# Eight of twelve blank 512-column matmuls in a graph kernel's opening replaced by six rounds of four fp32 matmuls over 32 rows each

## The chip, the cores and the metric

One Trainium2 chip, all eight of its cores, which run the same program on different graphs and don't talk to each other. The time is the device time in microseconds of the slowest core. The median of three runs of the kernel before is 319.88 us (319.25 to 320.23).

## The reference, cut to what matters

Sixteen graphs of 512 nodes with 384 features; each core has two.

```python
# stage 0: attention with 12 heads of 32, masked and shifted by the adjacency
q, k, v = (split_heads(x @ W + b) for W, b in ((Wq, bq), (Wk, bk), (Wv, bv)))
scores = where(adj > 0, q @ k.T / sqrt(32) + beta * adj, -9e15)
x = layernorm(x + softmax(scores) @ v)
# stage 1: two graph layers
for l in range(2):
    u = (triangles of h @ (h @ W_left[l].T).T and h @ (h @ W_right[l].T).T) / sqrt(384)
    a = exp(u) * adj
    h = relu(layer_norm((a / a.sum()) @ (h @ W_lin[l].T + b_lin[l])))
x = layernorm(x + h)
```

## The kernel before, in words

Every engine has its own program, written out by hand; semaphores join them. Nothing is scheduled by a tool, so the order of an engine's work is the order of the code.

Where full precision is needed, an operand is split into a high part of type fp32r and a low part that holds the rest, and a product is three matmuls (high by high, high by low, low by high) for each of three chunks of 128 features. fp32r operands go through TensorE in one record each. Some matmuls take plain fp32 operands instead: `times_v` (L519), whose stationary tile is 32 columns wide, so that the four heads `j` of a group write the partitions `j*32` to `j*32+31` of one bank, and the corner tiles of the layers' scores (L705), with 128 columns. Each plain fp32 matmul leaves two records in the trace.

The opening, on which the change bears, runs so:

- SyncE loads the first 128 columns of Wq, the three chunks of the transposed features `x_raw`, the first columns of Wk, then the adjacency and the rest.
- VectorE clears `q_stack[1][:, 0, :]` (L1396) and raises `blank_ready`. TensorE waits for it and runs `keep_busy(12)`: twelve matmuls of these zeros (96 rows, 128 x 512), all into bank `ps_t[0]`. Nothing reads what they write.
- `project_qk` (L471) then makes group 0 of q. Its first three matmuls need one chunk of x each, as ScalarE has turned it into fp32r (`x_hi`, L825). Five more blanks stand between the first and the second of them, three between the second and the third. Six more matmuls follow, three with the low part of the weights (`wq_lo`, L1101 of VectorE) and three with the low part of x (`x_lo_dve`, L1106 of VectorE), then nine for k.
- Each finished projection is split by ScalarE and VectorE (L833, L1117), spread over four stacks by eight matmuls (L740, L741) and copied; then the 96 score tiles of the attention begin (L496, with the transposes of L503 and the products of L519 between them).

Groups 1 to 5 of q, k and all of v are projected between the tiles. After the attention come four layer slots (L661, L686, L712, L730); the last context product, L730 from `vals_last`, ends TensorE's work, and the last normalisations follow.

The lines from which the prediction's steps can be followed:

```python
for h in range(DC):                        # project_qk, group 0
    if G == 0 and part == 0:
        if h and w is w_q:
            keep_busy((5, 3)[h - 1])
        pe.wait_ge(x_hi, h + 1)
```

Of the kernel before, what the change touches and what calls it, by code (L numbers as in the profile page):

```python
# [28 lines left out]
P = 128  # L29
HD = D // H  # L30
# [41 lines left out]
def gnn_kernel(nc, x, xT, adj, adjT, Wq, bq, Wk, bk, Wv, bv, beta, WT_left, WT_right, WT_lin, b_lin, ln_a, ln_b,  # L72
               ln_a0, ln_b0, out):
    with ExitStack() as ctx:
        build(nc, ctx, x, xT, adj, adjT, Wq, bq, Wk, bk, Wv, bv, beta, WT_left, WT_right, WT_lin, b_lin, ln_a, ln_b,
              ln_a0, ln_b0, out)


def build(nc, ctx, x, xT, adj, adjT, Wq, bq, Wk, bk, Wv, bv, beta, WT_left, WT_right, WT_lin, b_lin, ln_a, ln_b,
# [4 lines left out]
    def sem(name):  # L84
        return ctx.enter_context(nc.semaphore(name))
# [96 lines left out]
    ps_s, ps_t, ps_o, ps_w = banks[0:3], banks[3:5], banks[5], banks[6:8]  # L182
# [25 lines left out]
    q_done, k_done, v_done = sem("q_done"), sem("k_done"), sem("v_done")  # L208
    q_hi, q_lo, k_hi, k_lo, v_out = sem("q_hi"), sem("q_lo"), sem("k_hi"), sem("k_lo"), sem("v_out")
    placed_act = sem("placed_act")  # L210
    blank_ready = sem("blank_ready")
    picks_clear, picks_ready, pick_done = sem("picks_clear"), sem("picks_ready"), sem("pick_done")
    picked_act, picked_dve = sem("picked_act"), sem("picked_dve")
# [247 lines left out]
    def _(pe):  # L461
# [282 lines left out]
        def keep_busy(count):  # L744

            for _ in range(count):
                nc.tensor.matmul(ps_t[0][:, :], q_stack[1][:, 0, 0:P], q_stack[1][:, 0, :], start=True, stop=True)

        pe.wait_ge(blank_ready, 1)
        keep_busy(12)  # L750
        for w, hi, lo, to, done in ((w_q, wq_hi, wq_lo, ps_w[0], q_done), (w_k, wk_hi, wk_lo, ps_w[1], k_done)):
            pe.wait_ge(hi, 1)
            project_qk(0, w, to, 0, order=(0, 2, 1))
# [343 lines left out]
    def _(dve):  # L1097
# [296 lines left out]
                                                ALU.subtract, ALU.mult).then_inc(out_dve, 1)  # L1394

        nc.vector.memset(q_stack[1][:, 0, :].bitcast(F32), 0.0).then_inc(blank_ready, 1)  # L1396
        nc.vector.memset(half[:, :], 0.5)
        nc.vector.memset(half_neg[:, :], -0.5).then_inc(consts, 1)
        first_lo(w_q, stage1, slice(0, P), SCALE, wq_hi, wq_lo)
# [368 lines left out]
```

## Time and profile before

| | |
|---|---|
| median of three runs | 319.88 us |
| time of the profiled execution | 318.07 us |
| its span, slowest core (core 5) | 316.3 us |
| spans of the eight cores | 314.7 to 316.3 us |
| TensorE busy | 303.1 us, 96% |
| VectorE, ScalarE, GpSimd busy | 229.8, 198.9, 111.6 us |

The span runs from a core's first instruction to its last; 1.8 us of the profiled execution's time lie outside it. The rows further down are of this one execution, of core 5 unless a row's group names another. A row of the timeline merges like instructions that follow each other, and gives the start of the first and the time to the end of the last.

### The profile page before, as it was taken

To read this page: it belongs to the slowest core of one execution; us is meant where nothing else is said; L and a number is where in the kernel's file an instruction comes from. 1 tells how busy PE (TensorE), PEld (TensorE's weight loads), DVE (VectorE), ACT (ScalarE), POOL (GpSimd) and SP (SyncE) were. 2 spreads that over 40 slices of the span, in tenths; PEclk is the share of its full clock that TensorE was granted. 3 is DMA by queue.
4 is the path that set the end of the run, shared out by engine and by line. 5 is a ranking of instruction groups with operands and counts; after the bars stand their busy time and mean duration, and the time that the engine had idled before them with its cause. 6 is when DMAs were issued, how large, how long until landed. Compare 5 with 4: busy or idle time off the path is not lost.

```text
span 316.3 us, 5775 instructions; the slowest of 8 cores (314.7 to 316.3 us)
## 1 busy us (share of the span) xinstructions
PE 303.1 (96%) x1981; PEld 256.5 (81%) x1981; DVE 229.8 (73%) x572; ACT 198.9 (63%) x430; POOL 111.6 (35%) x123
## 2 busy tenths in 40 slices
PE   8989999999999998999999999999999999999990
PEld 6669867877787766777788988999899998899990
DVE  1699676987978898785657783566966569559886
ACT  3577897888978999698841844048440185234565
POOL 6199259950000750019040117900027000255045
PEclk9999999999999999999999999999999999999997
DMA  6923775796432239200009400200000000000014
GB/s 139 270 74 86 179 206 121 189 254 136 103 83 49 68 85 261 107 1 1 3 6 234 152 2 0 53 24 0 4 0 0 2 0 0 2 0 1 2 50 149
DMA packets 17916, 24.49 MB, mean 77 GB/s; under 512 B 3296, under 2 KB 11104, under 8 KB 17888
## 3 DMA queue, kind: packets, MB, share of 16 engines
q1 hardware_dynamic: 17312, 24.03, 29.2%
q8 instruction: 16, 0.26, 0.3%
q10 hardware_dynamic: 576, 0.10, 0.2%
q14 instruction: 12, 0.10, 0.1%
HBM read 14.95 MB, written 1.57 MB: 52 GB/s over the span
## 4 chain that ended last, share of the span: by engine, by line
PE 83%; ACT 4%; DVE 4%; issue 4%; DMA 2%; POOL 2%; SPq 0%; POOLq 0%; DVEq 0%; ACTq 0%
PE bank L661 16%; PE bank L712 12%; PE bank L503 10%; PE bank L730 10%; PE bank L686 8%; PE bank L471 7%; PE bank L519 6%; PE bank L496 5%; PE bank L478 3%; DMA x_raw<-in_xT 2%; ACT sm L852 2%; PE bank L705 2%; DVE sm L1139 1%; PE bank L637 1%; ACT pT L860 1%
## 5 line engine op out<-in xcount | busy, mean ns | idle before, releaser
L852 ACT ACTIVATE sm<-sm,least 128x512 f32<-128x512 f32 x96 | 69.5, 724 | 10.4 <-DVE least L1139 9.8
L1139 DVE CUSTOM_DVE_ANT_0 sm<-bank,bias 128x512 f32<-128x512 f32 x96 | 64.5, 683 | 10.1 <-PE bank L496 9.1
L503 PEld LDWEIGHTS bank<-ident,sm 128*128 128x128 f32 x384 | 46.0, 140 | 16.3 <-issue 5.4
L503 PE MATMUL bank<-ident,sm 128*128 128x128 f32 x384 | 58.3, 274 | 0.9 <-ACT pT L860 0.3
L496 PE MATMUL bank<-k_stack,q_stack 96*128 96x512 f32 x96 | 40.9, 426 | 0.0
L1148 DVE COPY pT<-bank 128x512 f32<-128x512 f32 x41 | 28.1, 686 | 9.2 <-PE bank L503 9.1
L860 ACT COPY pT<-bank 128x512 f32<-128x512 f32 x48 | 27.7, 577 | 10.0 <-PE bank L503 9.8
L471 PE MATMUL bank<-xs,weights 128*128 128x512 f32 x108 | 32.0, 411 | 1.6 <-DVE weights L1101 0.8
L661 PE MATMUL bank<-xs,weights 128*128 128x512 f32 x108 | 29.5, 407 | 0.1
L730 PE MATMUL bank<-vals,e_part 128*128 128x386 f32 x144 | 25.9, 339 | 0.0
L730 PEld LDWEIGHTS bank<-vals,e_part 128*128 128x128 f32 x144 | 25.5, 189 | 0.2
L661 PE MATMUL bank<-hT,weights 128*128 128x512 f32 x108 | 25.1, 392 | 0.0
L661 PEld LDWEIGHTS bank<-hT,weights 128*128 128x128 f32 x108 | 20.0, 188 | 4.3
L471 PEld LDWEIGHTS bank<-xs,weights 128*128 128x128 f32 x108 | 18.7, 189 | 5.6 <-ACT xs L825 1.6
L519 PE MATMUL bank<-pT,v 128*32 128x256 f32 x384 | 23.2, 382 | 0.0
L901 ACT CAST vals<-bank 128x384 fp32r<-128x384 f32 x12 | 5.8, 482 | 25.8 <-PE bank L686 13.5
L661 PEld LDWEIGHTS bank<-xs,weights 128*128 128x128 f32 x108 | 18.8, 189 | 3.3 <-DVE xs L1213 0.3
L496 PEld LDWEIGHTS bank<-k_stack,q_stack 96*128 96x128 f32 x96 | 18.1, 189 | 2.0
L519 PEld LDWEIGHTS bank<-pT,v 128*32 128x32 f32 x384 | 11.2, 109 | 9.8 <-issue 2.6
L1624 POOL TENSOR_TENSOR m_ends<-m_left 128x384 f32<-128x384 f32 x4 | 4.1, 1016 | 42.1 <-DVE m_right L1219 42.1
L911 ACT ACTIVATE e_row<-e_row 128x512 f32<-128x512 f32 x16 | 10.1, 633 | 13.2 <-DVE e_row L1248 13.2
L1602 POOL TENSOR_TENSOR weights<-stage,weights 128x1152 fp32r<-128x1152 f32 x3 | 8.0, 2675 | 29.2 <-ACT weights L878 29.2
(184 smaller groups left out, 616.9 us busy)
## 6 DMA issues: line engine op xcount, KB each, us to landing
q_stack<-q_hi_part SPq DMA_DIRECT2D x40, 64.0 KB, 2.0
k_stack<-k_hi_part SPq DMA_DIRECT2D x40, 64.0 KB, 2.4
aT<-in_adjT SPq DMA_DIRECT2D x2, 1024.0 KB, 8.2
x_raw<-in_xT SPq DMA_DIRECT2D x6, 256.0 KB, 5.9
y<-in_x SPq DMA_DIRECT2D x2, 768.0 KB, 8.9
q_stack<-q_lo_part SPq DMA_DIRECT2D x20, 64.0 KB, 2.2
bias<-in_adj SPq DMA_DIRECT2D x1, 1024.0 KB, 8.5
k_stack<-k_lo_part SPq DMA_DIRECT2D x16, 64.0 KB, 2.0
```

What stands on the lines that cost most here:

```text
L471: last = nc.tensor.matmul(to[:, :], w[:, s, h, c * P:(c + 1) * P], xs[:, t, h, :], start=(part == order[0] and h == 0), stop=(part == orde ...
L496: nc.tensor.matmul(ps_s[T % 3][:, :], q_stack[G % 3][:, j, n * P:(n + 1) * P], k_stack[G % 3][:, j, :], start=True, stop=True).then_inc(s_ ...
L503: last = nc.tensor.transpose(ps_t[T % 2][:, m * P:(m + 1) * P], sm[:, T % RING, m * P:(m + 1) * P], ident[:, :])
L519: last = nc.tensor.matmul(ps_o[j * HD:(j + 1) * HD, 2 * h * P:(2 * h + 2) * P].rearrange("p (a q) -> p a q", a=2), v_sb[group_graph(G)][:, ...
L661: last = nc.tensor.matmul(ps_p[bank(k, r)][:, :], w[:, s, h, c * P:(c + 1) * P], hT[k % 2][:, t, h, :], start=(part == 0 and h == 0), stop ...
L686: last = nc.tensor.matmul(value_bank(k, n)[:, 0:D], hT[k % 2][:, s, h, n * P:(n + 1) * P], w[:, t, h, :], start=(n_mm == 1), stop=(n_mm == ...
L712: last = nc.tensor.matmul(to[:, lo:hi], m[:, s, h, t * P:(t + 1) * P], hT[k % 2][:, q, h, lo:hi], start=(n_mm == 1), stop=(n_mm == 9))
L730: last = nc.tensor.matmul(to[:, 0:HW], e_rows[:, s, t, n * P:(n + 1) * P], values[:, q, t, :], start=(n_mm == 1), stop=(n_mm == 3 * NT))
L852: nc.scalar.activation(tile, tile, ACT.Exp, bias=least[:, T % RING:T % RING + 1], scale=-1.0, accum_out=sums[G % 2][:, n, j:j + 1]).then_i ...
L860: nc.scalar.copy(pT[:, phase_buffer(T), j, :, :], ps_t[1][:, :].rearrange("p (m q) -> p m q", m=NT)).then_inc(pt_odd, 1)
L1139: nc.vector.tensor_tensor_reduce(out=sm[:, T % RING, :], in0=ps_s[T % 3][:, :], in1=bias[u][:, t // HG, :], scale=1.0, scalar=BIG, op0=ALU ...
L1148: nc.vector.tensor_copy(pT[:, phase_buffer(T), j, :, :], ps_t[0][:, :].rearrange("p (m q) -> p m q", m=NT)).then_inc(pt_even, 1)
```

## The change

Eight of the twelve opening blanks go. In their place come 24 matmuls in six rounds of four. A round takes rows 0 to 31, 32 to 63, 64 to 95 and 96 to 127 of the first buffer of the tile `sm`, of type plain fp32, both as the stationary operand (32 x 128) and as the moving one (32 x 512), and writes four banks in turn: `ps_t[0]`, `ps_t[1]`, `ps_s[0]`, `ps_s[1]`. VectorE clears this buffer ahead of two small constants and raises a new semaphore, `rows_blank`, for which TensorE waits between the four blanks that stay and the new rounds. The blanks between the first matmuls of the q projection stay as they are. Nothing reads what the new matmuls write, and the first real writer of each bank comes later in TensorE's own order.

```diff
+    rows_blank = sem('rows_blank')
...
         pe.wait_ge(blank_ready, 1)
-        keep_busy(12)
+        keep_busy(4)
+        pe.wait_ge(rows_blank, 1)
+        for _ in range(6):
+            for j, to in enumerate((ps_t[0], ps_t[1], ps_s[0], ps_s[1])):
+                rows = slice(j * HD, (j + 1) * HD)
+                nc.tensor.matmul(to[:, :], sm[rows, 0, 0:P], sm[rows, 0, :], start=True, stop=True)
...
         nc.vector.memset(q_stack[1][:, 0, :].bitcast(F32), 0.0).then_inc(blank_ready, 1)
+        nc.vector.memset(sm[:, 0, :], 0.0).then_inc(rows_blank, 1)
         nc.vector.memset(half[:, :], 0.5)
```

TensorE's program, from its first instruction to the end of group 0's projections; `q_stack` and `sm` are the cleared tiles, `xs,weights` the real operands. Before:

```order
L747 MATMUL bank<-q_stack 128x512 x12
L471 MATMUL bank<-xs,weights 128x512
L747 MATMUL bank<-q_stack 128x512 x5
L471 MATMUL bank<-xs,weights 128x512
L747 MATMUL bank<-q_stack 128x512 x3
L471 MATMUL bank<-xs,weights 128x512 x16
```

And now:

```order
L748 MATMUL bank<-q_stack 128x512 x4
L756 MATMUL bank<-sm 128x512 x24
L472 MATMUL bank<-xs,weights 128x512
L748 MATMUL bank<-q_stack 128x512 x5
L472 MATMUL bank<-xs,weights 128x512
L748 MATMUL bank<-q_stack 128x512 x3
L472 MATMUL bank<-xs,weights 128x512 x16
```

Ahead of the first real matmul stand 28 instead of 12; behind it nothing moved. VectorE's program in the same place, before:

```order
L1396 MEMSET q_stack 96x512
L1397 MEMSET half 128x4
L1398 MEMSET half_neg 128x4
L1101 SCALAR_TENSOR_TENSOR weights<-stage,weights 128x3x128
```

And now:

```order
L1402 MEMSET q_stack 96x512
L1403 MEMSET sm 128x512
L1404 MEMSET half 128x4
L1405 MEMSET half_neg 128x4
L1107 SCALAR_TENSOR_TENSOR weights<-stage,weights 128x3x128
```

One clearing of 128 x 512 stands in second place, ahead of the two constants and of the low part of the first weights.

## Rows read from the trace of the kernel before

**Rows 1.** The page, part 1: busy time, share of the span, instructions.

```profile
PE 303.1 (96%) x1981; PEld 256.5 (81%) x1981; DVE 229.8 (73%) x572; ACT 198.9 (63%) x430; POOL 111.6 (35%) x123
```

**Rows 2.** Waits of PE, core 5, 10 to 308 us: total, times, longest.

```profile
PE bank L471 <- DVE weights L1101: 0.8, 1, 0.8
```

**Rows 3.** Core 4, two lines: ns min/median/max, first and last start us.

```profile
L519 PE MATMUL bank<-pT,v x384: 379/379/404, 39.9 to 164.5; 128*32 128x256 f32 x192
L730 PE MATMUL bank<-vals_last,e_part_last x48: 333/338/342, 298.2 to 306.4; 128*128 128x386 f32 x48
```

**Rows 4.** The same two lines on core 5.

```profile
L519 PE MATMUL bank<-pT,v x384: 379/379/403, 41.5 to 166.2; 128*32 128x256 f32 x192
L730 PE MATMUL bank<-vals_last,e_part_last x48: 333/338/342, 299.7 to 308.0; 128*128 128x386 f32 x48
```

**Rows 5.** Spans of four of the cores.

```profile
core 1: 315.0 us, clock 0.995
core 4: 314.7 us, clock 0.995
core 5: 316.3 us, clock 0.995
core 6: 315.2 us, clock 0.994
```

**Rows 6.** Timeline of PE, core 5, opening: start, time, what [idle before].

```profile
1.50 4.99 PE L747 MATMUL bank<-q_stack 96*128 96x512 f32 x12 [1.50 <-DVE q_stack L1396]
6.33 0.40 PE L471 MATMUL bank<-xs,weights 128*128 128x512 f32 x1
6.57 1.31 PE L747 MATMUL bank<-q_stack 96*128 96x512 f32 x5
8.55 0.50 PE L471 MATMUL bank<-xs,weights 128*128 128x512 f32 x1 [0.67 <-ACT xs L825]
8.88 0.87 PE L747 MATMUL bank<-q_stack 96*128 96x512 f32 x3
9.80 4.20 PE L471 MATMUL bank<-xs,weights 128*128 128x512 f32 x16
```

**Rows 7.** The same of core 1.

```profile
1.50 5.49 PE L747 MATMUL bank<-q_stack 96*128 96x512 f32 x12 [1.50 <-DVE q_stack L1396]
6.79 0.68 PE L471 MATMUL bank<-xs,weights 128*128 128x512 f32 x1
7.27 1.73 PE L747 MATMUL bank<-q_stack 96*128 96x512 f32 x5
8.84 0.40 PE L471 MATMUL bank<-xs,weights 128*128 128x512 f32 x1
...
9.77 2.91 PE L471 MATMUL bank<-xs,weights 128*128 128x512 f32 x12
```

**Rows 8.** Core 6: a stretch at 5 us alone, and the third real matmul.

```profile
4.66 1.48 PE L747 MATMUL bank<-q_stack 96*128 96x512 f32 x3
...
9.59 3.81 PE L471 MATMUL bank<-xs,weights 128*128 128x512 f32 x16
```

**Rows 9.** A stretch of core 5: busy of engines, then clock, DMA share, GB/s.

```profile
1.50:6.50 5.00, 5.00 (x13) 3.99 (x14) 0.69 (x1) 2.43 (x3) 4.14 (x12) 1.00 0.75 155
```

**Rows 10.** Timeline of PE, core 5: plain fp32 matmuls.

```profile
41.46 1.93 PE L519 MATMUL bank<-pT,v 128*32 128x256 f32 x32
...
168.59 0.83 PE L705 MATMUL bank<-h_ends,m_ends 128*128 128x128 f32 x6
```

**Rows 11.** Weight loads of the same two lines: ns min/median/max.

```profile
L519 PEld LDWEIGHTS bank<-pT,v x384: 106/110/110, 41.5 to 165.9; 128*32 128x32 f32 x192
L705 PEld LDWEIGHTS bank<-h_ends,m_ends x48: 187/192/192, 168.5 to 292.5; 128*128 128x128 f32 x48
```

**Rows 12.** Timeline of DVE, core 5, opening.

```profile
0.96 0.48 DVE L1396 MEMSET q_stack<- 96x512 f32 x1 [0.96 <-PEq L1761]
...
4.15 0.69 DVE L1101 SCALAR_TENSOR_TENSOR weights<-stage,weights 128x384 fp32r<-128x384 f32 x1 [2.68 <-ACT weights L920]
...
9.04 1.88 DVE L1106 TENSOR_TENSOR xs<-x_raw,xs 128x512 fp32r<-128x512 f32 x3
```

## The prediction

> **What bounds the kernel now.** I read the page first: TensorE is busy 303.1 of 316.3 us [rows 1]. Its list of waits after 10 us on the slowest core is short; the largest is a single wait of 0.8 us [rows 2]. So TensorE's queue is the bound from the opening to its last matmul, and what matters is whether lateness in the opening lasts to the end. Two cores answer that. On core 4 the first attention product starts at 39.9 us and the last context product at 306.4; on core 5 at 41.5 and 308.0 [rows 3, 4]. Core 5 is 1.6 us late at 40 us and still 1.6 us late at 308, and its span is 1.6 us longer (316.3 against 314.7 [rows 5]). Nothing in between gives anything back, so the opening is priced one to one.
>
> The opening is read from the timeline. Twelve blanks start at 1.50 us. Core 6's stretch at 5 us holds three in 1.48 us: less the 0.63 us of the last one's own record, two steps of 0.427 us, which is 512 columns at 1.2 GHz [rows 8]. On core 5 the five blanks from 6.57 us take 1.31 us, four steps of 0.23 us [rows 6], close to 512 columns at 2.4 GHz. The column of the granted clock reads 1.00 over the slow stretch too [rows 9], so here the level is to be taken from the steps. When it rises differs by core. Core 1's first real matmul starts at 6.79 us, after twelve slow steps, and the next six steps take 8.84 - 6.79 = 2.05 us: three slow and three fast, so its clock rose at about 8.1 us [rows 7]. Core 5's came 0.46 us earlier, at 6.33, which is 0.46 / (0.427 - 0.233) = 2.4 fast steps, so it rose at about 5.8 us [rows 6].
>
> What is late in the opening? On core 5 both: TensorE waits 0.67 us for a chunk of x [rows 6]. On core 1 the third real matmul starts at 9.77 us straight behind its blanks [rows 7], and on core 6 at 9.59 [rows 8]. There TensorE's queue is full from 1.50 us on, and anything added ahead of the third real matmul delays all that follows.
>
> **The change part by part.** *Eight blanks go.* Each held TensorE one step: 0.43 us slow or 0.23 fast.
>
> *24 matmuls come.* No row of before has a matmul over 32 rows, so I take the nearest ones. Three corner matmuls of L705 (plain fp32, 128 columns, two records each) have six records in 0.83 us; less a last record of 0.27, five steps of 0.11 [rows 10]. One takes 0.22 us alone for 128 columns, so with 512 columns 0.87 us at the fast clock. L519's matmuls are plain fp32 too, 256 columns, sixteen of them in 32 records. Alone they would take 16 x 0.44 = 7.0 us. They take 1.93 us, less a last record of 0.38 and with one step of 0.22 added, 1.77 us [rows 10]: the four 32-wide strips run beside each other, 0.11 us per matmul. That overlap is of column strips; the change uses row strips, each with a bank of its own. From below the bound is the same full overlap, 0.87 us a round (0.216 per matmul; 0.43 at the slow clock); from above no overlap at all, 0.87 a matmul. I take full overlap, since L519 is the nearest row: same type, same four strips. So 24 new matmuls cost as much as 24 blanks, and the change adds the equal of 16 steps.
>
> *How many at which clock.* I keep the rise where each core had it. The four blanks end near 3.4 us. Core 5: until 5.8 us 5.6 of the 24 pass at 0.427; the other 18.4 at 0.216 take 4.0, to 9.8 us. Then the first real matmul, five blanks, the second, three blanks: ten steps of 0.233, and the third starts at 12.1 us instead of 9.80. Core 1: until 8.1 us 11 pass, the other 13 take 2.8, to 10.9; the third starts at 13.2 instead of 9.77, 3.5 us later. Core 6, which rose a little earlier, comes to 13.1 instead of 9.59, also 3.5.
>
> *What is hidden.* On core 5 the 16 real matmuls from the third on took 4.20 us against 3.81 on core 6 [rows 6, 8], since they waited 0.4 us for x, whose low parts were ready at 10.92 (9.04 + 1.88 [rows 12]). That wait ends, so core 5 is late by 2.3 - 0.4 = 1.9 us. Cores 1 and 6 had none to give. With their own spans [rows 5]: core 5 316.3 + 1.9 = 318.2, core 1 315.0 + 3.5 = 318.5, core 4, taken to be like core 6, 314.7 + 3.5 = 318.2, core 6 315.2 + 3.5 = 318.7. The slowest goes from 316.3 to 318.7 us: **+2.4 us**. The eight cores draw together, since the fixed queue now hides most of their different waits for x.
>
> *The clearing of sm and the new wait.* `q_stack`'s takes 0.48 us [rows 12]; the new one ends near 2.0 us. TensorE reaches the wait at 3.4 us, so it costs nothing; VectorE was idle 2.68 us before its next work at 4.15 [rows 12], which hides it there. Without that cover it would cost 0.5 us. Behind the wait on TensorE stands everything, but the wait is over by then. The four banks are first really written after group 0's projections, later in the same queue. No DMA is issued, moved or passed.
>
> Sum: the profiled execution's 318.07 us becomes 320.5. The three runs' median is 1.8 us above that execution; I add the same 2.4 to it: 319.88 + 2.4 = 322.3. I can't see where those 1.8 us lie. If they are later arrivals of x, part of the added work hides behind them, and I shade the forecast to **322.1 us**.
>
> **Rivals.** *A. The strips overlap, but not wholly.* A round has eight weight loads of 128 columns. L705's last 0.19 us each, where L519's 32-column ones last 0.11 [rows 11]. If loads go one after the other at 0.19, a fast round takes 1.5 us, not 0.87; the slow rounds (1.71) cover them. About 13 of core 1's 24 matmuls run fast, 3.3 rounds: +2.1 us, 324.2. Against it: L705's own step with a load in it is 0.11, and eight of these are 0.88. The Trainium skill, page "TensorE: Matmul & The Clock Gate", section on packing small matmuls, measures 3.07 times, not 4, for four row strips of 512 columns. An estimate by that page would put a fast round at 1.13 us and the time near 324.
>
> *B. The clock does not rise during the new matmuls.* Before, it rose behind 4.3 to 6.6 us of 96-row matmuls in one array; 32-row strips of fp32 may not count alike. Then 24 take 10.2 us, to 13.6, and the ten steps 2.3 to 4.3 more: the third real matmul at 16.0 to 17.9, on core 6 6.4 to 8.3 late, 5.3 to 7.2 on the slowest: 325 to 327, and to 330 if the 16 real ones are slow too. If instead each matmul's second record holds back the next strip (two steps for one), core 6's rounds last till about 16.1 us and the time is about 327.6. L519's 1.77 us, with the same two records, speaks against the latter.
>
> *C. No overlap.* Until 8.1 us 2.7 matmuls of 1.71 pass, the rest take 18.6: about +18, 338 us; with the clock low throughout, about 358.
>
> *D. Hidden behind x.* In the timed runs the slowest core waits for x 1.5 to 2.4 us longer than core 5 did here. The third real matmul could then start at 12 us before too, and the change costs 0 to 0.9: 319.9 to 320.8. For it: the 1.8 us between this execution and the median, and core 5's 0.67 us wait. Against: cores 1 and 6 had their third matmul at 9.77 and 9.59 with a full queue [rows 7, 8].
>
> *E. Faster.* One mechanism: in the timed runs the slowest core's clock rises much later than in this trace, and four strips at once bring it forward. Each step moved from slow to fast gives 0.19 us, and the added work costs at least 16 x 0.216 = 3.5 us on a full queue, so it decides only where more than 18 steps would move; 23 give 318.9. The cores read above are fast by 8.1 us, after 10 to 15 slow steps. Little speaks for it.
>
> **How the numbers follow.** Forecast 0.57 (321.0 to 323.4); A 0.12 (323.4 to 325); B 0.10 (325 to 330); C 0.03; D 0.12; E 0.06. A measurement of this kernel can tell about 0.3%, 0.96 us: faster is below 318.9 (E, 0.06), same up to 320.8 (D and the low edge of the forecast, 0.14), slower the rest, 0.80. The range 320.2 to 327.0 leaves out E, C, a third of D and half of B, together under 0.2.
>
> **What would show it.** After: L748 x4 from 1.50 us, then L756 with 48 records in twelve groups of four, 0.85 us a group slow and 0.43 fast; their end at 9.5 to 11.1 us; no wait of TensorE for x; the third L472 at 11.8 to 13.3 us; its lateness against before found again in the first L519 and the last L730, 1.9 to 3.5 us. Spans closer together than 1.6 us. The forecast falls if a group takes more than 0.43 us at the fast clock, if the steps are still slow after 8.5 us, or if the last L730 is less late than the third L472.

## The result and the profile after

| | before | after |
|---|---|---|
| median, runs on the same chip | 319.56 us (318.74 to 320.23, 4) | 321.64 us (321.28 to 321.89, 4) |
| ratio | | 1.0075, interval 1.0046 to 1.0105 |
| time of the profiled execution | 318.07 us | 321.48 us |
| spans of the cores | 314.7 to 316.3 us | 318.0 to 319.7 us |

The kernel is 2.1 us slower between the medians, inside the range and near the 322.1 us forecast. A second set of twelve executions, beside 33 of the kernel before, gave 321.55 us, ratio 1.0052 (1.0026 to 1.0078). The two profiled executions lie 3.4 us apart, more than the medians, and both numbers need explaining. Executions in which a whole die ran at a low clock are in no ratio or count of this text.

TensorE's totals in the page of the changed kernel, to be held against [rows 1]:

```profile
PE 306.6 (96%) x2021; PEld 257.1 (80%) x2021; DVE 230.7 (72%) x573; ACT 198.3 (62%) x430; POOL 111.6 (35%) x123
```

That is 3.5 us more busy time and 40 more records (eight blanks less, 48 records of the strips more), slowest core against slowest core. The opening on core 5, by the timeline of PE, against [rows 6]:

```profile
1.50 2.07 PE L748 MATMUL bank<-q_stack 96*128 96x512 f32 x4 [1.50 <-DVE q_stack L1402]
3.51 7.12 PE L756 MATMUL bank<-sm 32*128 32x512 f32 x48
10.56 0.50 PE L472 MATMUL bank<-xs,weights 128*128 128x512 f32 x1
10.90 1.32 PE L748 MATMUL bank<-q_stack 96*128 96x512 f32 x5
12.06 0.40 PE L472 MATMUL bank<-xs,weights 128*128 128x512 f32 x1
12.29 0.86 PE L748 MATMUL bank<-q_stack 96*128 96x512 f32 x3
13.00 1.30 PE L472 MATMUL bank<-xs,weights 128*128 128x512 f32 x5
```

The third real matmul starts at 13.00 us, not 9.80, and no row waits for x any more. Over the eight cores it starts at 12.61 to 13.55 us; forecast was 11.8 to 13.3. The clock of TensorE rose at 6.2 to 8.1 us on the eight cores, as before (5.4 to 8.1). Two stretches of core 6 show the price of the strips, one at each clock:

```profile
3.51 2.94 PE L756 MATMUL bank<-sm 32*128 32x512 f32 x12
...
9.03 1.03 PE L756 MATMUL bank<-sm 32*128 32x512 f32 x8
```

The first row holds three groups of four records, of which the first group starts 1.01 us ahead of the second and the second 0.85 us ahead of the third; the second row holds two groups at the fast clock, 1.03 less the last record's 0.59, so 0.43 us apart. That is 0.85 slow and 0.43 fast, as predicted, and all four strips start within 0.02 us of each other.

The lateness stays on most cores, as [rows 3, 4] said it would. Core 6, before and then after, with its first attention product and its last context product:

```profile
L519 PE MATMUL bank<-pT,v x384: 379/379/404, 40.2 to 164.9; 128*32 128x256 f32 x192
L730 PE MATMUL bank<-vals_last,e_part_last x48: 333/338/342, 298.5 to 306.8; 128*128 128x386 f32 x48
```

```profile
L520 PE MATMUL bank<-pT,v x384: 379/379/404, 44.5 to 169.6; 128*32 128x256 f32 x192
...
L731 PE MATMUL bank<-vals_last,e_part_last x48: 333/338/342, 303.2 to 311.4; 128*128 128x386 f32 x48
```

Over the eight cores the last context product is 2.1 to 4.6 us late; forecast was 1.9 to 3.5. Core 5 is the exception that gives something back: 3.2 us late at its third real matmul, 2.0 at the first attention product and 2.1 at the last context product.

What the forecast did not have is in the waits of PE on core 6, which is now the slowest (15 to 25 us, total, times, longest):

```profile
PE bank L741 <- DVE k_lo_part L1123: 1.3, 1, 1.3
```

Before, core 6 waited 0.3 us there. (`k_lo_part` is the low part of k, which VectorE makes.) Two timelines of core 6 after, VectorE and then GpSimd, show why:

```profile
15.52 0.75 DVE L1123 SCALAR_TENSOR_TENSOR q_lo_part<-bank,bq_col,q_hi_part 128x512 fp32r<-128x512 f32 x1 [4.56 <-ACT q_hi_part L839]
16.19 0.42 DVE L1203 TENSOR_SCALAR oT<-bias 128x512 f32<-128x512 f32 x1
16.52 0.83 DVE L1204 TENSOR_SCALAR bias<-bias,beta_neg 128x512 f32<-128x512 f32 x1
17.38 1.67 DVE L1211 TENSOR_TENSOR bias<-bias,oT 128x512 f32<-128x512 f32 x1
18.98 0.74 DVE L1123 SCALAR_TENSOR_TENSOR k_lo_part<-bank,bk_col,k_hi_part 128x512 fp32r<-128x512 f32 x1
```

```profile
13.32 1.95 POOL L1588 TENSOR_SCALAR bias_t<-bias 128x512 f32<-128x512 f32 x1 [7.37 <-DMA bias<-in_adj]
15.37 1.70 POOL L1590 TENSOR_SCALAR bias<-bias,beta_neg 128x512 f32<-128x512 f32 x1
17.15 1.35 POOL L1593 TENSOR_TENSOR bias<-bias,bias_t 128x512 f32<-128x512 f32 x1
```

VectorE builds the first tile of the mask bias between the low parts of q and of k. GpSimd builds the second tile at a time that the arrival of the adjacency sets, not TensorE. VectorE's work moved 3.2 us later, GpSimd's did not move with it, and so on this core the addition of L1211 met GpSimd's addition of L1593 and took 1.67 us. In the trace before, the same one took this on the same core, while GpSimd was in its first operation on the tile (L1581, 12.94 to 15.17 us) and not in its addition:

```profile
14.15 0.69 DVE L1205 TENSOR_TENSOR bias<-bias,oT 128x512 f32<-128x512 f32 x1
```

After, it ended 0.55 us behind GpSimd's. L1204 is longer too, 0.83 us where it takes 0.48 with GpSimd idle. Together the two are 1.3 us too long, and 1.3 us is the wait.

### The profile page after: what moved, and what is told of

Same layout as the page of the kernel before. It is cut to its first block, busy times and chain, and to the rows that moved or that the text cites. A ratio compares the mean times of both kernels' runs of the same rounds, so it can differ in the third digit from the quotient of the medians.

```text
span 319.7 us, 5856 instructions; the slowest of 8 cores (318.0 to 319.7 us)
## 1 busy us (share of the span) xinstructions
PE 306.6 (96%) x2021; PEld 257.1 (80%) x2021; DVE 230.7 (72%) x573; ACT 198.3 (62%) x430; POOL 111.6 (35%) x123
## 4 chain that ended last, share of the span: by engine, by line
PE 79%; ACT 5%; DVE 5%; issue 4%; DMA 3%; SPq 2%; POOL 2%; DVEq 0%; POOLq 0%; ACTq 0%
PE bank L662 16%; PE bank L713 12%; PE bank L731 10%; PE bank L504 8%; PE bank L687 8%; PE bank L472 6%; PE bank L520 5%; PE bank L497 4%; PE bank L479 3%; DMA q_stack<-q_lo_part 3%; PE bank L756 2%; SPq L389 2%; ACT sm L858 2%; PE bank L706 2%; PE bank L638 1%
## 5 line engine op out<-in xcount | busy, mean ns | idle before, releaser
L1145 DVE CUSTOM_DVE_ANT_0 sm<-bank,bias 128x512 f32<-128x512 f32 x96 | 64.5, 683 | 10.4 <-PE bank L497 9.4
L472 PE MATMUL bank<-xs,weights 128*128 128x512 f32 x108 | 31.6, 408 | 0.0
L907 ACT CAST vals<-bank 128x384 fp32r<-128x384 f32 x12 | 5.8, 482 | 25.8 <-PE bank L687 13.5
L472 PEld LDWEIGHTS bank<-xs,weights 128*128 128x128 f32 x108 | 18.9, 189 | 3.5 <-issue 0.8
L858 ACT ACTIVATION_READ_ACCUMULATOR sm<-sm,least 128x1 f32 x96 | 18.4, 192 | 0.0
L917 ACT ACTIVATE e_row<-e_row 128x512 f32<-128x512 f32 x16 | 10.1, 633 | 13.2 <-DVE e_row L1254 13.2
```

The lines of the kernel that those rows point to most:

```text
L472: last = nc.tensor.matmul(to[:, :], w[:, s, h, c * P:(c + 1) * P], xs[:, t, h, :], start=(part == order[0] and h == 0), stop=(part == orde ...
L858: nc.scalar.activation(tile, tile, ACT.Exp, bias=least[:, T % RING:T % RING + 1], scale=-1.0, accum_out=sums[G % 2][:, n, j:j + 1]).then_i ...
L1145: nc.vector.tensor_tensor_reduce(out=sm[:, T % RING, :], in0=ps_s[T % 3][:, :], in1=bias[u][:, t // HG, :], scale=1.0, scalar=BIG, op0=ALU ...
```

## The experiments

All ran interleaved with the kernel before, twelve executions of each kernel (five of the one without overlap). Where a trace is read, it is of one execution.

**The count alone, without strips.** In the kernel before:

```diff
-        keep_busy(12)
+        keep_busy(28)
```

> The kernel before with 28 plain blanks in place of 12: no strips, no fp32, no clearing of sm, no other banks. Theory (number of steps alone): the third real matmul at 12.5 to 13.6 us as in the changed kernel, ratio to before 1.006 to 1.010. Rival (the strips, their banks or the clearing carry part of the loss): 1.003 or less.

Measured: 321.70 us, ratio 1.0051 (1.0026 to 1.0076); the changed kernel on the same chip 321.55 and 1.0052. The opening on core 5, timeline of PE:

```profile
1.50 9.68 PE L747 MATMUL bank<-q_stack 96*128 96x512 f32 x28 [1.50 <-DVE q_stack L1396]
11.03 0.40 PE L471 MATMUL bank<-xs,weights 128*128 128x512 f32 x1
```

The third real matmul starts at 12.1 to 13.6 us over the cores. The ratio lies under the 1.006 to 1.010 expected; the kernel before was often slow on this chip, which is taken up below. What decides is the changed kernel beside it, 0.15 us away. Plain blanks in equal number give the same time, so the type, the strips, the banks and the clearing carry none of the loss that these runs can tell; the number of steps carries it.

**Fewer rounds.** In the changed kernel:

```diff
-        for _ in range(6):
+        for _ in range(2):
```

> Two rounds of four instead of six, all else of the change kept. Theory (a strip matmul costs one blank step, and what counts is the number of steps ahead of the third real matmul): 4 blanks and 8 strip matmuls are the 12 steps of before, plus about 0.2 us that the first round lost in the changed kernel (its second group began 1.01 us after the first, not 0.85). Third real matmul at 9.5 to 10.4 us, time that of before within 0.3%. Rival (the strips, the clearing or the new wait cost something of their own): 1 us or more above before. Second rival (four strips bring the clock up earlier, which would be a gain once their number is no burden): rise before 5.4 us on some core, and the time under before.

Measured: 318.79 us, ratio 0.9962 (0.9934 to 0.9990). The loss is gone, so four of the six rounds were the loss. But the kernel before was beaten by 0.4%, which a count of 12 against 12 does not give. The profiled clocks rose at 5.6 to 7.7 us, no earlier than before, which speaks against the second rival. Two cores had their third real matmul later than the 9.5 to 10.4 us expected, at 10.64 and 11.27, each behind a wait for x of 1.3 us.

**The clearing alone.** Before's twelve blanks, with the clearing of `sm` and the wait for it, no strips. In the changed kernel:

```diff
-        keep_busy(4)
+        keep_busy(12)
         pe.wait_ge(rows_blank, 1)
-        for _ in range(6):
+        for _ in range(0):
```

> The kernel before with the clearing of sm on VectorE and TensorE's wait for it, but all 12 blanks and no strips. Theory: hidden, the time of before within 0.3%. Rival (VectorE's 0.48 us lands somewhere): up to 0.5 us above.

Measured: 318.49 us, ratio 0.9999 (0.9978 to 1.0021). The interval alone would still allow the rival's 0.5 us; the trace does not. The clearing runs from 1.50 to 1.98 us, and behind it VectorE is idle for 2.3 us on core 0 ahead of its next large operation. So it is hidden, as said.

The profiled execution held something else. Core 4, timeline of PE, and then stretches with the busy times of PE, its weight loads, VectorE, ScalarE and GpSimd, the granted clock (0.50 is 1.2 GHz), the DMA share and GB/s:

```profile
6.99 1.31 PE L748 MATMUL bank<-q_stack 96*128 96x512 f32 x5
10.05 0.78 PE L472 MATMUL bank<-xs,weights 128*128 128x512 f32 x1 [1.75 <-ACT xs L831]
10.62 1.48 PE L748 MATMUL bank<-q_stack 96*128 96x512 f32 x3
11.90 3.44 PE L472 MATMUL bank<-xs,weights 128*128 128x512 f32 x11
```

```profile
10.00:11.00 1.00, 0.95 (x2) 0.81 (x3) 1.00 (x3) 0.80 (x2) 0.00 (x0) 0.55 0.90 297
11.00:12.00 1.00, 1.00 (x4) 0.76 (x3) 1.00 (x3) 0.34 (x1) 0.00 (x0) 0.50 1.13 278
12.00:13.00 1.00, 1.00 (x4) 0.81 (x3) 0.09 (x1) 0.00 (x0) 0.00 (x0) 0.50 0.90 266
13.00:13.60 0.60, 0.60 (x3) 0.45 (x3) 0.00 (x0) 0.00 (x0) 0.00 (x0) 0.57 1.02 328
13.60:15.00 1.40, 1.40 (x8) 1.14 (x7) 0.00 (x0) 0.47 (x1) 0.40 (x1) 1.00 1.01 341
```

A chunk of x came late, TensorE idled 1.75 us, and the clock that had risen at about 6.7 us was back at half from 10.1 to 13.5 us. This core took 318.7 us where the other seven took 314.8 to 316.8, with a mean clock of 0.987. The idle alone does not decide on a fall. In the kernel with thirteen blanks (below), core 4 got the same chunk at the same 10.05 us behind as long an idle, and its steps stayed fast:

```profile
6.97 1.31 PE L747 MATMUL bank<-q_stack 96*128 96x512 f32 x5
10.05 0.50 PE L471 MATMUL bank<-xs,weights 128*128 128x512 f32 x1 [1.77 <-ACT xs L825]
10.39 0.87 PE L747 MATMUL bank<-q_stack 96*128 96x512 f32 x3
11.10 3.81 PE L471 MATMUL bank<-xs,weights 128*128 128x512 f32 x16
```

Two more cores idled longer, 1.92 us in the second trace of two rounds and 2.17 us in the kernel before with its bias work moved (both kernels below), and their clocks did not fall either. So one of four idles of 1.75 us or more behind the rise was followed by a fall, and what decides is open. The pair does give the prices. The core with thirteen blanks took 316.6 us, 1.6 more than core 2 of the trace with the fall, which waited for no chunk of x (315.0). The fall added another 2.1: TensorE had its eighteenth real matmul 1.6 us later, and then waited 0.8 us for the low part of k instead of 0.2.

The mean clock is a mark by which an execution without a profile can be read, since each lists the cores' mean clocks. It is under 1 on every core, as the clock is at half for the last 5 to 8 us of a span; a further stretch at half like this one takes 0.005 off it. No core of the changed kernel lies under 0.991. I count executions with a core at 0.989 or less; the limit was chosen with these executions in view, and 0.988 gives 33 of 91 for before instead of 40:

| kernel | chip | such executions | their median | the others' |
|---|---|---|---|---|
| before | first | 21 of 33 | 320.73 | 318.53 |
| before | second | 8 of 28 | 319.66 | 318.47 |
| before | third | 11 of 30 | 320.68 | 318.51 |
| clearing alone | second | 2 of 11 | 320.28 | 318.32 |
| before, bias work ahead | second | 3 of 11 | 319.10 | 318.11 |
| two rounds (both times) | first, third | 2 of 24 | 319.6 | 318.6 to 318.8 |
| two rounds, bias work ahead | third | 3 of 11 | 319.80 | 318.57 |
| 13 blanks | third | 1 of 11 | 320.08 | 318.54 |
| 16 blanks | third | 1 of 11 | 319.68 | 318.97 |
| changed kernel | first | 0 of 12 | | 321.55 |
| 28 blanks | first | 0 of 12 | | 321.70 |
| changed kernel, bias work ahead | first | 0 of 12 | | 320.34 |
| 4 blanks | second | 0 of 12 | | 320.45 |

So the kernel before has slower and faster openings, 1.2 to 2.2 us apart by this mark. The mark does not separate them wholly: of the 57 single cores of before that took 318.0 us or more, 38 carry it and 19 do not. What held those 19 is open; a chunk of x that comes much later than 10 us, without a fall, would do it.

**Two rounds again, against one more blank.**

```diff
-        keep_busy(12)
+        keep_busy(13)
```

> Two rounds once more, beside a plain count of blanks on the same chip. Its first time it was 0.9962 of before, which the count of steps does not explain. New theory (the clock falls again): in some executions of before a core's chunk of x is late, TensorE idles over 1.5 us after its rise, and the clock falls back for 3.4 us, which costs that core about 2.5 us; such a run shows a core with a granted clock of 0.988 or less and a time over 320. Two rounds end 0.1 to 0.3 us later than 12 blanks, so the idle is shorter: no core under 0.989, 0.995 to 0.999 of before. Rival (a draw of the chip or the hour): 0.999 to 1.002.

> Thirteen plain blanks, one more than before, with no strips. It ends its opening queue 0.23 to 0.43 us later than before, about as two rounds do. Theory of the count (what two rounds gained came from the later end alone): the same time as two rounds, within 0.2%. Rival (strips hold the clock better than plain blanks over 96 rows do): the ratio of before, and cores at 0.988 or less in some runs, while two rounds have none.

Measured, on the third chip: two rounds 318.61 us, ratio 0.9975 (0.9945 to 1.0004); thirteen blanks 318.61 us, 0.9972 (0.9942 to 1.0002). The two are the same, so strips are no better than plain blanks, and the second rival of the two rounds is out with it. Both had one execution, of twelve and of eleven, with a core at 0.989 or less, so that strips would end the falls did not hold. Both intervals just reach 1, so the gain over before is at the limit of what can be told here. The reading that fits is that one more step in the queue makes marked executions rarer. Why it does is not shown, since the idle of core 4 above was no shorter with thirteen blanks.

Four more blanks than before:

```diff
-        keep_busy(12)
+        keep_busy(16)
```

> Sixteen plain blanks. Theory of the count: the four more steps cost 0.9 to 1.7 us on cores whose queue is full, and end the falls of the clock, so the slowest core has its third real matmul at 10.4 to 11.4 us; time between before and the changed kernel, 319.3 to 320.3, with a narrower spread than before. Rival (nothing is bought by more blanks): the whole 0.9 to 1.7 us above the fastest runs of before, and as wide a spread.

Measured: 319.03 us, ratio 0.9981 (0.9956 to 1.0005), 318.14 to 319.68: a narrower spread than before's 317.31 to 321.73 there, with one execution of eleven marked. The time is under the forecast 319.3 to 320.3, and the falls were not ended. In the trace the third real matmul starts at 9.46 to 11.71 us, on the slowest core later than the 10.4 to 11.4 expected. Four blanks more cost 0.5 us against the 318.5 of before's unmarked executions.

**Fewer blanks.**

```diff
-        keep_busy(12)
+        keep_busy(4)
```

> The kernel before with 4 blanks in place of 12 and nothing added, to price the other direction. TensorE then waits for the first chunk of x from about 3.4 to 5.3 us, and again between the chunks. If the blanks serve only to bring the clock up: the rise comes later than 8.5 us, since TensorE is not busy throughout; each later step costs 0.19 us, so a rise at 12 to 16 us costs 1.5 to 3 us where the third chunk of x had arrived at 9.3 us: 320.5 to 323. Rival (waits for x hide it): the time of before within 0.5 us.

Measured: 320.45 us, ratio 1.0045 (1.0025 to 1.0064). On the eight cores the steps became fast at 9.5 to 15.9 us instead of by 8.5, and the third real matmul started at 9.66 to 11.63, so too few blanks lose here about what sixteen too many lose.

**No overlap.** In the changed kernel:

```diff
-                rows = slice(j * HD, (j + 1) * HD)
+                rows = slice(0, HD)
```

> The changed kernel with all 24 new matmuls on rows 0 to 31, so that nothing can overlap; four banks as before. Theory (overlap over strips made the changed kernel's 24 cheap): each takes two records of 0.85 us at the slow clock or 0.43 at the fast one. If the clock rises under one strip as under four: third real matmul near 29 us, time near 338 us. If one busy strip does not bring the clock up: the 24 take 41 us, and the time is 355 to 360 us. Rival (the overlap has another cause than strips, as the banks): the time of the changed kernel.

Measured: 357.11 us, ratio 1.1201 (1.1169 to 1.1233). Core 0, timeline of PE:

```profile
39.51 5.32 PE L756 MATMUL bank<-sm 32*128 32x512 f32 x6
44.76 0.80 PE L472 MATMUL bank<-xs,weights 128*128 128x512 f32 x1
45.36 2.33 PE L748 MATMUL bank<-q_stack 96*128 96x512 f32 x5
```

48 records now take 41.2 us (3.51 to 44.76), 0.86 us each: as much for one record as in the changed kernel for four. The four banks were kept, so the overlap is due to the strips. The clock never rose while one strip was busy.

**VectorE's bias work moved ahead.** In the changed kernel, and by itself in the kernel before:

```diff
+        first_bias()
+        first_bias_sum()
         part_lo(0, ps_w[0], q_hi, bq_col, q_part, q_stacked, q_lo)
-        first_bias()
-        first_bias_sum()
```

> The changed kernel, with VectorE's three operations on the first tile of the bias moved ahead of the low part of q. In the changed kernel VectorE waits 3 to 5 us before that low part, and runs the three behind it, beside GpSimd's work on the next tile of the bias, which has not moved with TensorE; on core 6 one of them took 1.67 us, and the matmuls that spread k waited 1.27 us for the low part of k. Theory (this meeting is the second term of the loss on the slowest core): the wait falls under 0.4 us on every core, and the time is 0.3 to 1.0 us under that of the changed kernel. Rival (the meeting is harmless on most executions, only the count of steps matters): the time of the changed kernel within 0.2 us.

> The changed kernel once more, on the chip and beside the runs of before that the other three share. Every theory: ratio to before 1.005 to 1.010. Its profile shows whether the longest wait for the low part of k comes again, and on which cores: by the theory of the meeting with GpSimd it is 0.3 to 1.3 us on some cores, and which ones changes with the arrival of the adjacency.

Measured on the first chip: moved, 320.34 us, ratio 1.0021 (0.9996 to 1.0046); unmoved, 321.55 us, 1.0052 (1.0026 to 1.0078). In the unmoved kernel's profile seven cores wait for the low part of k, three of them 1.3 us; core 0's row, and VectorE's addition there:

```profile
PE bank L741 <- DVE k_lo_part L1123: 1.3, 1, 1.3
```

```profile
17.99 1.66 DVE L1211 TENSOR_TENSOR bias<-bias,oT 128x512 f32<-128x512 f32 x1
```

It need not be the addition that is held. On core 1 it was the scaling ahead of it, beside GpSimd's addition from 16.46 to 17.81 us:

```profile
16.58 1.51 DVE L1204 TENSOR_SCALAR bias<-bias,beta_neg 128x512 f32<-128x512 f32 x1
```

In the two traces of the changed kernel, on each of the sixteen cores the wait for the low part of k is, within 0.1 us, what VectorE's three operations take beyond their 0.42, 0.48 and 0.69 us with GpSimd idle. On the two cores where none was lengthened there is no wait. So it is not their place in the order that costs, but their lengthening beside GpSimd's work.

Moved, no core waits there, and the addition runs long before; core 4's timeline of DVE:

```profile
11.20 0.69 DVE L1211 TENSOR_TENSOR bias<-bias,oT 128x512 f32<-128x512 f32 x1
16.04 0.75 DVE L1123 SCALAR_TENSOR_TENSOR q_lo_part<-bank,bq_col,q_hi_part 128x512 fp32r<-128x512 f32 x1 [4.14 <-ACT q_hi_part L839]
```

The meeting is worth 1.2 us of the changed kernel's time, a little over the 0.3 to 1.0 expected. The rival falls. The spans of the eight cores are now 318.2 to 318.7 us.

> The kernel before with VectorE's three bias operations ahead of the low part of q. In its trace four cores wait 0.3 us or more for the low part of k, with one bias operation at 0.83 to 1.00 us instead of 0.48 to 0.69. VectorE was idle for 1.0 to 1.7 us ahead of the low part of q, and the three need 1.6 us, so q may be late by up to 0.6 us where k gains 0.4. Theory: the two about cancel, within 0.3% of before. A gain above 0.3% would make it the better version; a loss would say that the low part of q is the more urgent.

Measured: 318.72 us, ratio 0.9995 (0.9971 to 1.0020). Nothing, as said: before has no such meeting of that size to lose.

And in the kernel with two rounds, on the third chip:

> Two rounds, and VectorE's first bias operations ahead of the low part of q. In the changed kernel that move took 1.2 us off, since VectorE had 4 to 5 us of idle time there; in the kernel before it gave nothing, with 1.0 to 1.7 us of it. Two rounds leave VectorE about as little as before. Theory: within 0.3 us of two rounds, perhaps 0.2 below. If it gained 0.5 us or more, it is the best version.

Measured: 318.88 us, ratio 0.9970 (0.9948 to 0.9993), no better than two rounds; the two about cancel, as said. The best versions are two rounds or thirteen blanks, 0.3% to 0.4% under before on the two chips where before is marked most often; none beats its unmarked executions.

## Why the prediction was right, and where its sum was not

The range, the sign and the main mechanism held; one term was missing, and the median came out near the forecast in part by luck. By its own steps:

- **TensorE is the bound and lateness in the opening lasts: right on seven cores, where it stays or grows.** Core 6 is late by 3.2 us at its third real matmul (12.83 against 9.59), 4.2 at its first score tile and 4.5 at its span's end. Of the 1.3 that came on top, 1.0 is the longer wait for the low part of k (1.3 against 0.3); 0.4 between the tiles was not studied. On core 5 the sign given for a wrong forecast, a last L730 less late than the third L472, did come: 3.2 us shrank to 2.1. The prediction counted 0.4 of cover there; the wait of 0.8 us in [rows 2], which it read as small and left out of the sum, is gone after the change and was most of the rest. The slowest core had no such cover, so the total did not depend on it.
- **A strip matmul costs one blank step: right, shown twice.** 0.85 and 0.43 us a group, and 28 plain blanks give the same time. The Trainium skill, page "TensorE: Matmul & The Clock Gate", section on packing small matmuls, has a measured speedup of 3.07 times for four row strips. This case's traces do not agree: four strips took 0.85 us where one took 0.86, so 4.0 times, and the measurement counts. The estimate of 1.13 us for a fast round by that page of the Trainium skill was too high by the same token; it took 0.86.
- **The clock rises where it did: right within its scatter.** The changed kernel's cores rose at 6.2 to 8.1 us in its profile and at 5.5 to 7.9 in the second one. But a core does not keep its own moment, as the prediction supposed: core 5 rose at 5.8 us before and at 7.0 after. The first group lost 0.16 us more, not foreseen.
- **Third real matmul at 11.8 to 13.3 us, no wait for x: right**, up to 0.3 us late on the latest core.
- **Spans closer together than 1.6 us: wrong.** They lie 1.7 us apart, 318.0 to 319.7, since the meeting with GpSimd hits the cores unequally. With VectorE's work moved away they lie 0.5 apart, so the queue does draw them together.
- **The clearing and the new wait: free, shown.**
- **+2.4 us on the slowest core: too small for the profiled execution, which moved 3.4.** Core 6 was to end at 318.7 us and ended at 319.7. The step "what is hidden" looked for cover on TensorE alone and put the effect on the other engines at nothing. It missed what VectorE's delayed work would meet: GpSimd's work on the next tile, which did not move with it. That is 1.0 us on core 6, and moving the work away took 1.2 us off the median.
- **+2.4 carried over to the median: right in size for the wrong reason.** I supposed that the 1.8 us between the profiled execution and the median were later arrivals of x, behind which added work hides (rival D). Late chunks of x are part of it: by the pair of cores above, a chunk at 10.05 us costs 1.6 us, and a fall of the clock, where one follows, 2.1 more. So late chunks with a fall behind them cost more than late chunks alone. On the first chip the changed kernel is 3.0 us above the unmarked executions of before (321.55 against 318.53) and 0.8 above the marked ones. The added steps alone, without the meeting, cost 320.34 - 318.53 = 1.8 us. So the medians' 2.1 us are the added steps (about 1.8) and the meeting (1.2), less what before loses in some executions to late chunks and falls, which the changed kernel hides behind its longer queue. That the two left-out terms, the meeting and this loss, come out about equal is luck. The share of such executions differed from chip to chip, and with it the ratio.

Rival A is out: L756's weight loads last 0.19 us each, and a fast round with eight of them takes 0.86, not 1.5. Rival B is out, as the clock rose during the strips. C was the right price for a kernel without overlap, 357 against 358. D was half true in its premise. E's direction exists, but not by its mechanism: the rise comes hardly earlier (5.2 to 8.2 us in the two traces of two rounds, 5.4 to 8.1 before), and thirteen plain blanks do what two rounds of strips do.

That falls are what the thirteenth blank saves is not shown. It rests on counts of executions and on one trace of a fall; no kernel forced a fall alone. On the first chip 21 of 33 executions of before are marked and 1 of 12 with two rounds; on the third 11 of 30 of before and 6 of 45 of the four kernels whose opening queue is a little longer, though 3 of these 6 are among the 11 of one kernel, two rounds with the bias work ahead.

## What to carry to other kernels

Price warm-up work in steps of the queue that it stands in: where a core's queue is full until its data comes, each step too many is lost to the end, and too few leave TensorE idle and slow for longer. When an engine's work is delayed, look at which engine next to it works to a fixed time, and what the two will then do at once. A single profiled execution is one draw: where the other executions list mean clocks, read them before a difference of medians is put down to one cause.

## What the runs showed of the hardware

- The clock did not rise while one strip was busy: in 41 us of unbroken matmuls over 32 rows a record took 0.86 us to the last, and the clock rose only at 48 to 51 us, in the 96- and 128-row matmuls behind. With four strips at once, behind four 96-row blanks, it rose at 5.5 to 8.4 us, like with the 96-row blanks alone.
- The clock once fell behind an idle of 1.75 us, from 10.1 to 13.5 us, and did not behind idles of 1.77, 1.92 and 2.17 us on three other cores.
- Each plain fp32 matmul leaves two records, and for four strips the records start in groups of four within 0.02 us. The trace doesn't name a record's strip; since one strip alone takes 0.86 us for each of its records, a group should hold one record of each strip.
- VectorE's addition of two 128 x 512 tiles took 0.69 us with GpSimd idle, 0.69 us inside GpSimd's first operation on its tile (core 6 before), and 1.67 us when it started 0.23 us behind the start of GpSimd's addition of 1.35 us, ending 0.55 us behind it. The scaling L1204, 0.48 us with GpSimd idle, took 1.51 us beside that addition.
